# A fused two-layer block: in its eight-bit last layer one scaling moves to ScalarE, the bias rows to GpSimd and the last maximum is taken in two steps; one output projection of the attention moves behind transposed scores

## What was changed

Four edits. (1) `ym` of batches 1 to 7 is computed on ScalarE, two batches ahead, behind the copy `y8T`; `yq` is also two ahead, no longer three. (2) The bias rows are prepared on GpSimd, from the time the scale is known, in five steps. (3) The maximum of the last batch is taken of its first tile as soon as that is normalised, and of its second tile together with the maxima of all the others in one reduction. (4) At t == 8, `project(6)` stands behind `scores_by_key(7, 1)` and `values(7, 0, ...)`.

```diff
--- before.py
+++ after.py
@@ -229,7 +229,7 @@
         ex_.close()
         moe.close()
 
-        xn_sb = sb("xn_sb", [P, TILES * D])
+        xn_sb = sb("xn_sb", [P, TILES * D + 2])
         one2 = sb("one2", [2, P], F32R)
         bon = sb("bon", [2, D])
         boh = sb("boh", [2, D], F32R)
@@ -263,7 +263,7 @@
         rsum2 = sb("rsum2", [P, C, HEADS])
         att_o = sb("att_o", [P, C, U, P])
         oT = sb("oT", [P, C, S])
-        amx = sb("amx", [P, B + 1])
+        amx = sb("amx", [P, B])
 
         yq = sb("yq", [P, 3, 2 * D])
         ym = sb("ym", [P, 2, 2 * D])
@@ -274,6 +274,7 @@
         bf_sb = sb("bf_sb", [2, D])
         bfp = sb("bfp", [2, D])
         bfh = sb("bfh", [2, D], F32R)
+        bfm = sb("bfm", [2, D])
         bfn = sb("bfn", [2, D], F32R)
         zf = sb("zf", [P, 2, 2 * D], BF16)
         of = sb("of", [P, 4, 2 * D])
@@ -317,9 +318,9 @@
             "x3_ok var3_ok rstd3_ok xc3_ok xn3_ok amax_ok")
 
         (red_ok, red_done, scale_ok, scale2_ok, one2_ok, bfn_ok, wf8_ok, yq_ok, ym_ok, ye_ok, yt_ok, y8_ok, y8_done, y8T_ok, acc_done,
-         zf_ok, of_ok) = sems(
+         zf_ok, of_ok, xn3_half) = sems(
             "red_ok red_done scale_ok scale2_ok one2_ok bfn_ok wf8_ok yq_ok ym_ok ye_ok yt_ok y8_ok y8_done y8T_ok acc_done zf_ok "
-            "of_ok")
+            "of_ok xn3_half")
         chunk_in = [sem(f"chunk_in{k}") for k in range(LOADS)]
         gathered = [sem(f"gathered{k}") for k in range(2)]
         y_stored = [sem(f"y_stored{k}") for k in range(2)]
@@ -550,15 +551,18 @@
                 if 0 < t - 1 < B:
                     split_keys(t - 1)
 
-            def scaled_up(b):
-
-                wait(pool, ye_ok, b - 1)
-                pool.tensor_scalar(ym[:, b % 2, :], xn_sb[:, cols(b, U * D)], red[:, 12:13], None,
-                                   ALU.mult).then_inc(ym_ok, 1)
-
-            pool.wait_ge(scale2_ok, 1)
-            for b in range(1, B):
-                scaled_up(b)
+
+            pool.wait_ge(scale_ok, 1)
+            pool.wait_ge(bf_in, 16)
+            own.mark(pool.tensor_scalar(red[0:2, 14:15], red[0:2, 6:7], red[0:2, 7:8], -1.0, ALU.mult, ALU.mult))
+            own.settle()
+            own.mark(pool.tensor_scalar(bfp[:], bf_sb[:], red[0:2, 14:15], None, ALU.mult))
+            own.settle()
+            own.mark(pool.tensor_copy(bfh[:], bfp[:]))
+            own.settle()
+            own.mark(pool.tensor_scalar(bfm[:], bfh[:].bitcast(F32), ident[0:2, 1:2], None, ALU.mult))
+            own.settle()
+            pool.tensor_tensor(bfn[:], bfm[:], bfp[:], ALU.subtract).then_inc(bfn_ok, 1)
 
         @block.scalar
         def _(act):
@@ -783,6 +787,8 @@
                 for u in range(U):
                     t = cols(2 * b + u, D)
                     ins = nc.scalar.activation(xn_sb[:, t], xn_sb[:, t], ACT.Copy, scale=rstd3[:, b % 2, u:u + 1])
+                    if b == B - 1 and u == 0:
+                        ins.then_inc(xn3_half, 1)
                 ins.then_inc(xn3_ok, 1)
 
             act.wait_ge(l1_in, 16 * 4)
@@ -831,14 +837,23 @@
                 wait(act, of_ok, b - 1)
                 nc.scalar.activation(zf[:, b % 2, :], bank[4 + b % 4][:], ACT.Copy, scale=red[:, 13:14]).then_inc(zf_ok, 1)
 
+            def scaled_up(b):
+
+                wait(act, ye_ok, b - 1)
+                nc.scalar.activation(ym[:, b % 2, :], xn_sb[:, cols(b, U * D)], ACT.Copy,
+                                     scale=red[:, 12:13]).then_inc(ym_ok, 1)
+
             act.wait_ge(scale_ok, 1)
-            for b in range(3):
-                scaled(b)
+            scaled(0)
             act.wait_ge(scale2_ok, 1)
+            scaled_up(1)
+            scaled(1)
+            act.wait_ge(scale2_ok, 2)
             for b in range(B):
                 copy_y8T(b)
-                if b + 3 < B:
-                    scaled(b + 3)
+                if b + 2 < B:
+                    scaled_up(b + 2)
+                    scaled(b + 2)
                 rescale(b)
 
         @block.vector
@@ -1196,7 +1211,7 @@
             quantise_wf()
             dve.wait_ge(l1_in, 16 * 4)
             dve.wait_ge(y_done, BLOCKS)
-            dve.memset(amx[:, B:B + 1], 1e-12).then_inc(amax_ok, 1)
+            dve.memset(amx[:, B - 1:B], 1e-12).then_inc(amax_ok, 1)
             dve.memset(nmx[:], 0.0)
             then(dve.tensor_scalar(bon[:], bo1_sb[:], -1.0, None, ALU.mult))
             then(dve.tensor_copy(boh[:], bon[:]))
@@ -1207,6 +1222,17 @@
             then(dve.tensor_reduce(own_col[:], heads, AX, ALU.add))
             then(dve.tensor_reduce(own_head[:], own_col[:].rearrange("p j i -> p i j"), AX, ALU.add))
             dve.tensor_copy(sel[:], wide(own_head[:], LK)).then_inc(sel_ok, 1)
+            def largest_of_last():
+
+                dve.wait_ge(amax_ok, B)
+                dve.tensor_reduce(xn_sb[:, TILES * D + 1:TILES * D + 2], amx[:, 0:B], AX, ALU.max, apply_absolute_value=True)
+                dve.wait_ge(xn3_half, 1)
+                then(dve.tensor_reduce(xn_sb[:, TILES * D:TILES * D + 1], xn_sb[:, (TILES - 2) * D:(TILES - 1) * D], AX,
+                                       ALU.max, apply_absolute_value=True))
+                dve.wait_ge(xn3_ok, B)
+                dve.tensor_reduce(red[:, 0:1], xn_sb[:, (TILES - 1) * D:TILES * D + 2], AX, ALU.max,
+                                  apply_absolute_value=True).then_inc(red_ok, 1)
+
             for t in range(B + 5):
                 if 0 <= t - 1 < B:
                     spread2(t - 1)
@@ -1231,17 +1257,16 @@
                     stats2(t, 0)
                     combine(t, 1)
                     stats2(t, 1)
-                if 0 <= t - 5:
+                if 0 <= t - 5 < B - 1:
                     largest_of(t - 5)
-
-            dve.wait_ge(amax_ok, B + 1)
-            dve.tensor_reduce(red[:, 0:1], amx[:], AX, ALU.max, apply_absolute_value=True).then_inc(red_ok, 1)
+            largest_of_last()
             dve.wait_ge(red_done, 2)
             then(dve.tensor_reduce(red[:, 2:3], bank[0][:, 0:P], AX, ALU.max))
             then(dve.reciprocal(red[:, 4:5], red[:, 2:3]))
             then(dve.tensor_scalar(red[:, 6:7], red[:, 4:5], FP8_MAX, FP8_MAX, ALU.mult, ALU.min))
             dve.sem_inc(scale_ok, 1)
             then(dve.tensor_scalar(red[:, 12:13], red[:, 6:7], 2.0 ** 20, None, ALU.mult))
+            dve.sem_inc(scale2_ok, 1)
             dve.tensor_scalar(ym[:, 0, :], xn_sb[:, 0:U * D], red[:, 12:13], None, ALU.mult).then_inc(ym_ok, 1)
             then(dve.reciprocal(red[:, 8:9], red[:, 6:7]))
             dve.tensor_scalar(red[:, 13:14], red[:, 8:9], red[:, 9:10], None, ALU.mult).then_inc(scale2_ok, 1)
@@ -1275,13 +1300,7 @@
 
             exponents(0)
             push(0)
-            then(dve.tensor_scalar(red[0:2, 14:15], red[0:2, 6:7], red[0:2, 7:8], -1.0, ALU.mult, ALU.mult))
             pull(0)
-            dve.wait_ge(bf_in, 16)
-            then(dve.tensor_scalar(bfp[:], bf_sb[:], red[0:2, 14:15], None, ALU.mult))
-            then(dve.tensor_copy(bfh[:], bfp[:]))
-            dve.scalar_tensor_tensor(bfn[:], bfh[:].bitcast(F32), ident[0:2, 1:2], bfp[:], ALU.mult,
-                                     ALU.subtract).then_inc(bfn_ok, 1)
             exponents(1)
             push(1)
             for b in range(1, B):
@@ -1668,12 +1687,14 @@
                 if 0 <= t - 1 < B:
                     transpose_max(t - 1)
                     scores_by_key(t - 1, 0)
-                if 0 <= t - 2 < B:
+                if 0 <= t - 2 < B and t != B:
                     project(t - 2)
                 if 0 <= t - 1 < B:
                     scores_by_key(t - 1, 1)
                     values(t - 1, 0, 0)
                     values(t - 1, 0, 1)
+                if t == B:
+                    project(t - 2)
 
 
             whole(0, 2, 0)
```

## The computation

```python
def _L1_ffn_ref(input, weight, bias):
    def quant_fp8(x):
        amax = jnp.max(jnp.abs(x))
        scale = jnp.minimum(448.0 / jnp.maximum(amax, 1e-12), 448.0)
        return jnp.clip(x * scale, -448.0, 448.0).astype(jnp.float8_e4m3fn), 1.0 / scale
    w_fp8, w_scale = quant_fp8(weight)            # 256 x 256
    x_fp8, x_scale = quant_fp8(input.reshape(-1, 256))
    acc = jnp.matmul(x_fp8.astype(jnp.float32), w_fp8.astype(jnp.float32).T)
    return (acc * (x_scale * w_scale) + bias).astype(jnp.bfloat16).reshape(input.shape)

# x is (8, 256, 256), ctx (8, 120, 128)
x = x + tanh(g_xattn[0]) * attention_1_head(layernorm(x), ctx)
x = x + tanh(g_ffn[0]) * mixture_of_8_plus_4_experts_top_2(layernorm(x))
x = x + tanh(g_xattn[1]) * attention_16_heads(layernorm(x), ctx)   # ends in concat @ Wo + bo
x = x + tanh(g_ffn[1]) * _L1_ffn_ref(layernorm(x), weight, bias)   # one maximum over all of x
```

## Baseline

| what | value |
|---|---|
| median of 3 runs (lowest, highest) | 422.3 us (420.96, 423.46) |
| profiled execution, own time / span | 420.8 / 419.0 us |
| busy share PE / DVE / ACT / POOL | 84% / 63% / 56% / 38% |
| mean granted TensorE clock | 0.896 |
| last normalised batch ready to last maximum (`amx`, one 128x512 reduction, 0.69 us, then a 128x9 one, 0.16 us) | 386.73 to 387.64 us |
| scale known (`red` L1242) | 388.9 us |
| bias rows `bfn` ready (VectorE, four steps) | 393.83 us |
| starts of `pull(0)` to `pull(7)`, L1267 | 391.63, 395.15, 398.48, 401.30, 404.13, 406.95, 409.15, 411.44 us |
| GpSimd `ym` 128x512, mean of 7 | 2147 ns |
| GpSimd cast of 128x240, subtraction of 128x240 | 416, 700 ns |
| end of the last `of`, then the store | 416.1 us |

### One profiled run, no edit

One profiled execution on the slowest core, in us unless ns is written; L12 is line 12 of the kernel. 1 busy time (PEld: TensorE's weight loads), 2 busy tenths in 40 slices (PEclk: granted clock), 3 DMA queues, 4 the chain that ended last, 5 costly groups with the idle time before them and its releaser, 6 DMA issues.

```text
span 419.0 us, 9159 instructions
## 1 busy us (share of the span) xinstructions
PE 351.5 (84%) x2931; PEld 270.0 (64%) x2932; DVE 265.5 (63%) x656; ACT 235.7 (56%) x480; POOL 160.1 (38%) x196
## 2 busy tenths in 40 slices
PE   2989998996999999999999805789989998783485
PEld 1768887544888888888888703556766666552232
DVE  1659876663556666544444644667988886725994
ACT  2498986212555555555555405277788878554463
POOL 4396789012222222222220178343355301000770
PEclk9999999765999999999999965599999999989555
DMA  7995112101224343323332123210111000000022
GB/s 201 338 418 231 52 50 102 52 25 25 72 84 135 92 134 94 107 75 75 75 75 64 50 76 77 50 52 2 52 52 35 20 0 4 2 2 0 0 100 100
DMA packets 17367, 34.04 MB, mean 81 GB/s; under 512 B 3605, under 2 KB 9258, under 8 KB 16314
## 3 DMA queue, kind: packets, MB, share of 16 engines
q1 hardware_dynamic: 12874, 23.47, 16.0%
q0 software_dynamic: 3600, 9.53, 8.9%
q10 hardware_dynamic: 864, 0.66, 0.6%
HBM read 24.33 MB, written 9.31 MB: 80 GB/s over the span
## 4 chain that ended last, share of the span: by engine, by line
PE 67%; ACT 9%; DVE 8%; issue 7%; POOL 5%; DMA 4%; SPq 0%; ACTq 0%; DVEq 0%; POOLq 0%
PE two L1482 13%; PE two L1599 5%; PE two L1563 5%; PE two L1470 5%; PE two L1471 4%; PE two L1472 4%; PE two L1642 4%; PE two L1501 4%; DMA wl<-in_wmoe 2%; PE two L1579 2%; PE two L1492 2%; POOL yg L509 2%; ACT vT L766 2%; PE two L1395 2%; PE two L1349 2%
## 5 line engine op out<-in xcount | busy, mean ns | idle before, releaser
L499 POOL DMA_INDIRECT xg<-xn_d,slot_i x39 | 37.3, 955 | 113.0 <-PE two L1492 95.0
L1063 DVE SCALAR_TENSOR_TENSOR gate<-th,two 128x512 f32<-128x512 f32 x39 | 26.8, 686 | 42.8 <-ACT th L679 42.8
L1470 PE MATMUL two<-wh,gh 128*128 x156 | 47.3, 303 | 0.2
L1471 PE MATMUL two<-wl,gh 128*128 x156 | 44.0, 282 | 0.0
L1472 PE MATMUL two<-wh,gl 128*128 x156 | 44.0, 282 | 0.0
L679 ACT ACTIVATE th<-two 128x512 f32<-128x512 f32 x39 | 23.3, 598 | 35.5 <-PE two L1482 35.5
L1146 DVE TENSOR_REDUCE nm<-two 128x8 f32<-128x960 f32 x32 | 35.5, 1150 | 12.3 <-PE two L1579 12.3
L1501 PE MATMUL two<-ident,gate 128*128 128x128 f32 x156 | 41.8, 271 | 0.0
L761 ACT ACTIVATE pT<-two 120x1024 f32<-120x1024 f32 x32 | 31.0, 1025 | 12.8 <-PE two L1599 12.8
L1482 PE MATMUL two<-wl,xh 128*128 x78 | 38.1, 489 | 0.0
L1482 PE MATMUL two<-wh,xl 128*128 x78 | 38.0, 487 | 0.0
(11 more groups left out here) (233 smaller groups left out, 917.0 us busy)
## 6 DMA issues: line engine op xcount, KB each, us to landing
wl<-in_wmoe SPq DMA_DIRECT2D x8, 1024.0 KB, 15.8
y_d<-y_sb SPq DMA_DIRECT2D x39, 128.0 KB, 1.7
xn_d<-xq SPq DMA_DIRECT2D x8, 256.0 KB, 2.0
xz<-xn_d SPq DMA_DIRECT2D x8, 256.0 KB, 2.7
out_x<-of SPq DMA_DIRECT2D x8, 256.0 KB, 2.0
x_sb<-in_x SPq DMA_DIRECT2D x1, 1024.0 KB, 7.9
x_sb<-in_x SPq DMA_DIRECT2D x1, 768.0 KB, 4.8
xg<-xn_d,slot_i POOLq DMA_INDIRECT x39, 3.1
```

Of the source, the lines that this page charges most:

```text
L499: pool.indirect_dma_start(xg[:, n % 2, :], None, xn_d, bass.IndirectOffsetOnAxis(ap=slot_i[:, n:n + 1], axis=0)).then_inc(gathered[n % 2], 16)
L1063: dve.scalar_tensor_tensor(gate[:, k, :], th[:], 1.0, bank[2 + k][:], ALU.add, ALU.mult).then_inc(gate_ok, 1)
L1470: pe.matmul(dst, gh[:, k, a], wh[:, bass.ds(w, D)], start=c == 0, stop=False)
L1471: pe.matmul(dst, gh[:, k, a], wl[:, bass.ds(w, D)], start=False, stop=False)
```

## Timing with the edit

Change in run time: +1.2%.

| | before | changed |
|---|---|---|
| median of 10 runs each (lowest, highest) | 421.11 us (417.95, 425.99) | 426.48 us (423.05, 432.91) |
| ratio of times | | 1.0124, 95% interval 1.0072 to 1.0175 |
| profiled execution, own time / span | 420.8 / 419.0 us | 427.4 / 425.6 us |
| last transposes of the maxima, start | 366.98 us | 370.88 us |
| from there to the start of the last variance | 17.65 us | 20.25 us |

The ratios, and the means over several executions, leave out executions more than 1.5% above the fastest of their kernel. The kernel became 1.2% slower. The first 3.9 us of the two spans' difference arise before any of the moved or rewritten work has run, and are not put down to the change: in a second trace of the changed kernel the last transposes of the maxima start at 367.86 us.

The account below looks back on a forecast made before the run. The prediction took the two touched stretches to be bound by chains of waits across engines, not one full engine. Projection +0.9, maximum -0.4 and eight-bit layer 0.0 gave +0.5 us: 422.8 us, range 420.6 to 425.2.

Parts of the forecast that it names:

- The order around the moved projection: Last batch's scores to last products with values: scores start 2.6 us earlier, products wait for projection's addition, end 0.1 us later at full clock.
- The clock there: Bias rows and moved projection end at 374.9 us at full clock, 376.5 at half; last products 0.1 to 1.7 later, +0.9 taken.
- The maximum in halves: Behind the last normalisation: only half of a 128x512 reduction is left and one short reduction goes, -0.4 us.
- A batch of the eight-bit layer: Loop over ScalarE in the eight-bit layer: pull, copy, scaling and exponent together take 2.93 us a batch, from 2.82.
- The eight-bit layer in sum: Whole eight-bit layer: pull(0) 0.2 us earlier, six steps reach pull(6) where it was, last two no faster than 2.3 us; 0.0 us.
- a way to slower: Half clock lasts through the moved projection and GpSimd's bias rows come a microsecond late, holding back the second transposes: 425.0 us.

## Looking back

### Why the prediction was wrong

The prediction was no measurable change, 422.8 us with a range to 425.2; the changed kernel took 426.5 us, 1.2% above before. The main cause is the moved output projection of batch 6: done alone, it made the kernel 0.9% slower (ratio 1.0093, 1.0055 to 1.0132), and with it alone put back the changed kernel was 0.5% above before instead of 1.1 to 1.2%. "The stretch" below runs from the last transposes of the scores' maxima, just ahead of the moved work, to the last variance: 17.65 us before, 20.25 us changed.

- **The order around the moved projection: right.** The prediction counted that the last scores start earlier, but that the last products with values then wait for the projection and its addition in their PSUM bank, and end 0.1 us later than before if the clock is full. With unused transposes put into TensorE's waits the clock was full there, and these products ended 9.92 us behind the start of the stretch (376.11 + 1.07 - 367.26), 0.19 us later than the 9.73 before.
- **The clock there: the step that failed.** The prediction let the clock of 0.50 touch bias rows and projection alone, for 1.6 us at most, as in the trace of before; it took +0.9 us, with +1.7 as the worst case. The stretch grew by 2.60 us (2.61 in a second trace). In the changed kernel the clock of 0.50 lasted 6.8 us instead of 3.4 and covered most of the scores, the first products with values and the bias rows; these products took 1.94 us instead of 1.07. The projection itself, which the prediction had priced at the lower clock, ran at full clock in 1.99 us. In two other kernels with the new order (the projection written to another bank, and the projection moved alone) the lower clock lasted 10.2 and 13.7 us, and the stretch took 21.2 and 24.2 us. Where scores, products and projection ran at full clock, with the unused transposes in TensorE's waits, the stretch took 18.9 us and the whole kernel was 0.4% above before. The mistake is to carry over a clock that one order of work had shown to another order. In the kernel before, the moved projection had kept TensorE busy from 369.25 to 372.82 us, between the two halves of the scores, and the clock came back to full at about its end. Without it, TensorE waited 1.2 us there for the exponential that frees the next PSUM pair, and another 0.93 us for VectorE later. The Trainium skill, "TensorE: Matmul & The Clock Gate", section "What's actually happening", puts it as "the default state is throttled, and activity releases the throttle". By that rule a move that takes dense work away and adds waits lengthens the stretch at the lower clock; the traces with the moved projection agree (6.8 to 13.7 us instead of 3.4). Where the clock falls is another matter. With the projection moved alone it fell at nearly the same place as before (2.6 and 2.5 us into the stretch); what changed was how long it stayed down. In the changed kernel it fell about a microsecond earlier, ahead of any moved instruction. Ten unused transposes in the first wait of the kernel before left its 3.4 us as they were, in the one trace there is. Which of the waits counts most was not taken apart.
- **Order and clock in that term.** The 3.4 us at the lower clock were already in the time of before. As an estimate, the old order with its projection at 1.99 instead of 3.57 us would take 16.1 us for the stretch (17.65 - 1.58). The new one at full clock would take 17.8 (18.88 with the unused transposes, less 1.06 for a later projection that ran at the lower clock there). So about 1.8 of the 2.6 us would be the longer chain and about 0.8 the lower clock lasting longer. No run shows the old order at full clock.
- **The maximum in halves: right.** -0.4 us forecast; 3.07 us became 2.68 us.
- **A batch of the eight-bit layer: right.** 2.93 us forecast, 2.97 us measured, from 2.82. Without GpSimd beside it, VectorE's residual addition takes 0.75 us, not 1.09, but VectorE then waits 0.68 us a batch for the scaling on ScalarE, which stands behind the copy of the batch before. The gain turned into a wait. The Trainium skill, "SBUF — State Buffer", section "SBUF: two separate sides", tells of a port pair that GpSimd and a VectorE operation with two SBUF inputs lock against each other for a whole instruction. The 1.09 against 0.75 us agrees that the two get in each other's way, but not with a lock for a whole instruction: the addition ran from 405.33 to 406.42 us, inside GpSimd's scaling from 404.30 to 406.75 us.
- **The eight-bit layer in sum: 0.0 forecast, +0.5 measured, a term too small.** The bias rows on GpSimd were ready 6.17 us behind the last maximum on TensorE, as late as on VectorE before (6.13), though the first 2x256 step began 1.7 us behind it instead of 4.5: the four such steps take 4.5 us there, the three on VectorE took 1.6. Product and rescaling of batch 0 therefore came no earlier, and ScalarE's copy of batch 1, which is queued behind that rescaling, had to wait for them. The second batch took 3.43 us instead of 2.97, which is nearly all of the 0.5 us. The first took 3.18 us where 2.93 had been counted, against a start of the layer that was 0.37 us earlier and not 0.2. That the bias rows hold back the second batch is read from the trace; the prediction had named it as a way to slower, and no run changed the bias rows alone. The Trainium skill, "GPSIMD Engine Reference", section "4.1 Engine selection", calls GpSimd about two times slower for two-input elementwise work and near line rate for one input; here its one-input cast took 0.66 us against 0.28 us, so for this small tile the measured ratio is 2.4 where the page says near 1.

What is left open: in the two traces the changed kernel loses 2.7 us from the start of the stretch on, but the runs 3.0 to 7.4 us. So the failed term, +2.6 us where 0.9 had been taken, does not by itself put the time beyond the range: 2.7 us above the 421.1 of before, or above the 422.3 that the prediction started from, lies inside it. Executions in which the lower clock lasts longer may account for some of the rest: span and time at the lower clock rise together, by about 0.35 us per us over 46 executions of the kernel before, and the changed kernel spent 91.4 us there instead of 85.2. With the projection put back the trace shows 0.1 us and the runs 0.5% (0.2 to 0.9%); in those executions the lower clock lasted 89.7 us instead of 85.2. Where in the kernel that is was not found. What the old order would take at full clock was not seen either, since filling the first wait in it did not keep the clock up.

### What to carry to other kernels

Before moving a block of matmuls away from a place, look at what TensorE will wait for there once it is gone: a block that looks as if it were in the way may be filling a wait that another engine sets, and the granted clock of the rows after it depends on that. Price the moved chain at both clocks over its whole length, not over the piece that was slow before. And when an operation goes to an engine with room, look at what stands ahead of it in that engine's order: here a scaling queued behind a copy made a loop across three engines that takes 2.97 us a batch, longer than the 2.82 us of VectorE's work that it was to shorten.

### What the runs showed of the hardware

- The stretch at granted clock 0.50 (1.2 GHz) in one and the same place of the same order was 6.8, 6.8, 10.2 and 13.7 us long in four traces with the moved projection (the changed kernel twice, then with the other bank, then the move alone), and 3.4 us in all three with the old order. It is a spread that one profile doesn't show. With unused transposes in two waits of the new order the clock did not fall there; it fell 14.7 us behind the last transposes of the maxima, in the next projection.
- Mean span and mean time at the lower clock go together in all kernels: 419.2 and 85.2 us before, 423.4 and 93.6 with the projection moved alone, 423.0 and 93.0 with it in another bank, 423.0 and 91.4 changed, 421.5 and 89.7 with it put back, 420.4 and 85.7 with the waits filled, 418.3 and 81.8 with the first wait filled in the kernel before.
- GpSimd needs 1.35 and 1.49 us for a 2x256 scaling by a column, where VectorE took 0.77 us beside a busy GpSimd, and 2.1 us on the mean for a 128x512 one, where ScalarE takes 0.71 us.
